# A graph layer and an expert layer on one core: shorter first steps in the last stage, and chunks between the parts of the first layer norm

### What does this kernel compute?

```python
# x: (12500, 256); 212,500 edges src -> dst with a weight each, sorted by dst
# first: graph layer on layernorm(x)
support = feature @ W1
out = segment_sum(w * support[src], dst) + support
out = relu(batchnorm(out) * gamma + beta)
out = out @ W2
x = x + segment_sum(w * out[src], dst) + out
# then: 8 experts, the best two of each row, on t = layernorm(x)
probs = softmax(t @ router_w.T)
rw, re = top_k(probs, 2);  rw = rw / max(rw.sum(-1), 1e-12)
y = t
for e in range(8):
    h = gelu(t @ w1[e] + b1[e])
    y = y + combine[:, e] * (h @ w2[e] + b2[e])
x = x + y
```

### Which lines change?

The first superblock of four blocks becomes two superblocks of two blocks, so that there are 28 steps' worth of superblocks instead of 27; `ROWS`, which groups stores to `h2`, keeps the same block boundaries. In a step without experts four chunks are placed after each part of `first`. The eight weight pieces are split within the two blocks of step 0, and the rows of superblock 1 are loaded ahead of the second expert weights.

```diff
-SBS = [(b, SB) for b in range(0, NB - 2 * SB, SB)] + [(b, 2) for b in range(NB - 2 * SB, NB, 2)]
+SBS = [(b, 2) for b in range(0, SB, 2)] + [(b, SB) for b in range(SB, NB - 2 * SB, SB)] + [(b, 2) for b in range(NB - 2 * SB, NB, 2)]
-ROWS = {4: 0, 9: 5, 14: 10, 19: 15, NS - 1: 20}
+ROWS = {5: 0, 10: 6, 15: 11, 20: 16, NS - 1: 21}
+WAT = [(2, 5, 8, 11), (5, 9, 13, 17)]
@@ moe_order
         for _ in nxt:
-            pass
+            for _ in range(4):
+                tick()
         for _ in flow[0]:
             pass
@@ build
-        small = sb("small", [P, 968])
+        small = sb("small", [P, 640 + 12 * NS])
@@ sp_last
             rows(0, B.Zb[0], zsrc, ld_z[0])
+            rows(1, B.Zb[1], zsrc, ld_z[1])
             e.wait_ge(wsp, 2 * WP)
@@
                     if t >= 4:
                         e.wait_ge(st_o[t % 4], 32 * (t // 4))
-                    rows(t, B.Zb[t % 4], zsrc, ld_z[t % 4])
+                    if t >= 2:
+                        rows(t, B.Zb[t % 4], zsrc, ld_z[t % 4])
@@ dve_last, chunks
-                        if t == 0 and k % 9 == 8:
-                            weights(2 * b + k // 9)
+                        if t == 0 and k in WAT[b]:
+                            weights(WP * b + WAT[b].index(k))
```

More of the change, by code:

```diff
@@ L1976, in dve_general_edges @@
                     k = TG * w + t
-                    e.wait_ge(etr, 12 + k + 1)
+                    e.wait_ge(etr, 16 + k + 1)
                     e.tensor_copy(to[w][:, t * PG:(t + 1) * PG, :],
```

### Where does the old version spend its time?

One profiled execution on the slowest core, in us unless ns is written; L12 is line 12 of the kernel. 1 busy time (PEld: TensorE's weight loads), 2 busy tenths in 40 slices (PEclk: granted clock), 3 DMA queues, 4 the chain that ended last, 5 costly groups with the idle time before them and its releaser, 6 DMA issues.

```text
span 4469.4 us, 89063 instructions
## 1 busy us (share of the span) xinstructions
PE 3842.3 (86%) x28089; PEld 3372.7 (75%) x28089; DVE 3647.4 (82%) x10223; ACT 3213.0 (72%) x6844; POOL 2929.4 (66%) x3137
## 2 busy tenths in 40 slices
PE   1688888888878898897679899989999999999998
PEld 1688878888867777776358788778878887788888
DVE  8798888889868888887558888888888888888886
ACT  3699888899977777776346666666666667666665
POOL 0366666667755665662777777777777777777761
PEclk6799999999989999999569999999999999999999
DMA  9798888888888989886434444444444444444331
GB/s 263 274 326 323 323 315 316 315 322 295 292 313 300 312 307 303 310 309 218 146 108 118 122 119 124 116 122 124 119 121 116 127 116 121 117 127 117 114 99 34
DMA packets 325083, 912.00 MB, mean 204 GB/s; under 512 B 49977, under 2 KB 136082, under 8 KB 322114
## 3 DMA queue, kind: packets, MB, share of 16 engines
q0 software_dynamic: 150336, 475.32, 32.2%
q1 hardware_dynamic: 172106, 417.55, 28.7%
q10 hardware_dynamic: 2172, 13.35, 0.9%
HBM read 575.92 MB, written 330.10 MB: 203 GB/s over the span
## 4 chain that ended last, share of the span: by engine, by line
PE 42%; DVE 18%; DMA 14%; ACT 10%; issue 7%; POOL 6%; SPq 1%; ACTq 0%; DVEq 0%; POOLq 0%
PE ps L1613 8%; PE ps L1634 7%; DMA X<-h,tabT 6%; PE ps L1364 5%; POOL X L1436 5%; DMA msgd<-A,tabT 4%; PE ps L1503 3%; ACT A L908 3%; DVE S L1310 3%; DVE low L1314 2%; DMA L<-msgd 2%; PE ps L843 2%; PE ps L1104 2%; PE ps L1507 2%; PE ps L812 2%
## 5 line engine op out<-in xcount | busy, mean ns | idle before, releaser
L1436 POOL DMA_INDIRECT X<-h,tabT x1530 | 1505.8, 984 | 553.9 <-issue 361.3
L908 ACT ACTIVATE A<-ps,A 128x256 f32<-128x256 f32 x1856 | 743.5, 517 | 77.6 <-PE ps L844 75.5
L959 POOL DMA_INDIRECT msgd<-A,tabT x464 | 563.6, 1215 | 337.8 <-ACT A L908 234.7
L1485 ACT ACTIVATE gH<-X,tabT 128x256 fp32r<-128x256 f32 x1020 | 497.3, 504 | 360.4 <-DMA X<-h,tabT 340.3
L1464 DVE SCALAR_TENSOR_TENSOR gL<-X,tabT,gH 128x256 fp32r<-128x256 f32 x1020 | 487.6, 478 | 152.9 <-ACT gH L1485 151.7
L843 PE MATMUL ps<-winH,DT 128*128 128x256 f32 x1856 | 512.7, 308 | 50.3 <-issue 38.5
L1452 DVE TENSOR_SCALAR s<-iota,tabT 128x125 fp32r<-128x125 f32 x1700 | 549.6, 337 | 0.8
L844 PE MATMUL ps<-winL,DT 128*128 128x256 f32 x1856 | 472.7, 286 | 0.0
L1505 PE MATMUL ps<-gH,s 128*125 128x256 f32 x1134 | 369.0, 327 | 95.9 <-ACT gH L1485 74.8
L843 PEld LDWEIGHTS ps<-winH,DT 128*128 128x128 f32 x1856 | 361.8, 195 | 67.4 <-issue 53.8
L1715 ACT ACTIVATE ps<-ps,b1T 128x500 f32<-128x500 f32 (+1 forms) x432 | 264.4, 612 | 162.6 <-PE ps L1613 160.6
(11 more groups left out here) (314 smaller groups left out, 11215.4 us busy)
## 6 DMA issues: line engine op xcount, KB each, us to landing
L<-msgd SPq DMA_DIRECT2D x300, 520.0 KB, 6.0
L<-msgd SPq DMA_DIRECT2D x100, 650.0 KB, 5.9
A<-sbd SPq DMA_DIRECT2D x58, 805.0 KB
msgd<-A SPq DMA_DIRECT2D x100, 390.0 KB
X<-h,tabT POOLq DMA_INDIRECT x1530, 2.8
winR<-h SPq DMA_DIRECT2D x116, 128.0 KB
A<-in_x SPq DMA_DIRECT2D x10, 1120.0 KB
h<-A ACTq DMA_DIRECT2D x10, 1120.0 KB
```

The lines of the kernel that those rows point to most:

```text
L908: e.activation(M[:, n, 0:F], psum[4 + v % 4][:, (n % 2) * F:(n % 2 + 1) * F], ACT.Identity, scale=M[:, n, F + 2:F + 3]).then_inc(evc, 1)
L959: e.indirect_dma_start(msgd, bass.IndirectOffsetOnAxis(ap=idxI[g % 4][:, t:t + 1], axis=0), msg[g % 3][:, t * 4 * RW:(t + 1) * 4 * RW], No ...
L1436: e.indirect_dma_start(B.G[c % GRL], None, h2, bass.IndirectOffsetOnAxis(ap=tab3[:, c, 0:1].bitcast(I32), axis=0)).then_inc(gatl[c % GRL], 16)
L1485: e.activation(B.gH[c % HR2][:, :], B.G[c % GRL], ACT.Identity, scale=w_).then_inc(g_hi, 1)
```

### How long did it take before?

| what | value |
|---|---|
| time, median of 3 runs | 4461.8 us (4460.33 to 4470.79) |
| time of the profiled execution | 4471.23 us |
| its span | 4469.4 us |
| TensorE (PE) busy | 3842.3 us, 86% |
| VectorE (DVE) busy | 3647.4 us, 82% |
| ScalarE (ACT) busy | 3213.0 us, 72% |
| GpSimd (POOL) busy | 2929.4 us, 66% |
| mean granted clock of TensorE | 0.932 |
| first gather of the last stage | at 2125.85 us |
| last gather of the last stage | at 4377.39 us |

### What did the forecast say?

The prediction took GpSimd's gathers to set the pace for most of the last stage. From 4461.8 us it took off 6.5 for the gather stall and added 1 for an extra dense-layer step: about 4456 us, range 4446 to 4466.

### Faster or slower?

The kernel needs nearly the same time, 0.18% more.

| | before | after |
|---|---|---|
| time, median of 34 runs each | 4466.74 us (4455.97 to 4481.82) | 4475.22 us (4461.52 to 4484.37) |
| ratio, with its 95% interval | | 1.0018 [1.0012, 1.0024] |
| time of the profiled execution | 4471.23 us | 4474.94 us |

The changed kernel is slower by 0.18%, about 8 us. Measured over 34 runs, the kernel before has a median of 4466.7 us; the 4461.8 us given ahead of the prediction came from three of them. Besides the edits in the diff, the changed kernel has another count at one semaphore wait of VectorE, in a path of the program that neither profile shows running.

What follows compares the result with a forecast made beforehand.

Steps and rivals of the forecast that it cites:

- The gathers of GpSimd set the pace of the last stage: Most of the last stage: gathers go one per 1.28 us, so expert work moved forward fills TensorE's spare time without advancing gathers.
- The one stall of the gathers: First layer norm of the last stage: gathers stand 6.5 us behind a chunk's matmul; removing this saves 6.5 us at the end.
- Nothing near the end changes: End of the last stage: the last steps keep the same blocks, so no change there.
- The extra step: Stage before the last, sharing the table of steps: one more small step of its dense layer adds about 1 us.
- The denser splitting of the expert weights: Eight splittings fall into 36 chunks instead of 72; VectorE has room, the second weight load may hold it some microseconds.
- the expert work beside 72 chunks: Two blocks of expert work beside 72 chunks could overload TensorE at clock 0.50 until the clock rises.
- The rival way to a slower kernel: TensorE overloads at clock 0.50, the ring fills, a 10 to 15 us stall: about 4470 us; no separate chance given.
- The sum is 4461.8 - 6.5 + 1: Whole kernel: starting time, minus the removed gather stall, plus the dense layer's added small step, about 4456 us.
- The base of 4461.8 us: Time of the kernel before, from which the forecast subtracted 6.5 us and added 1 us.

### Why was the prediction wrong?

The prediction said 4456 us, 6 us faster; the kernel is about 8 us slower, and 4475.2 us lies outside the range of 4446 to 4466. It gave 0.79 to a change within 0.3%, and the change of 0.18% is within, but on the other side: a loss of about 12 us that it did not see outweighed a gain of about 7 that it did. The main cause is a line of the diff that looks like bookkeeping. A small tile grew from 968 to 976 columns, and the 100 KB per partition of `acc`, the tile of all 12,500 rows, allocated behind it, slid from a start at a multiple of 256 bytes to 32 bytes past one. With that one edit in the kernel before and nothing else, the kernel took 4464.7 us against 4458.6 (ratio 1.0015 [1.0004, 1.0026]); with the changed kernel padded back to a multiple of 256, it took 4458.2 us against the same 4458.6 (0.9992 [0.9981, 1.0004]), and not 0.18% more. With every tile behind the small one shifted but `acc`, the read stage took 796.3 us and the stores 52.7; the kernel before had 797.8 and 51.8, the changed kernel 804.4 and 58.2.

- *The gathers of GpSimd set the pace of the last stage, and TensorE's spare time is worth nothing.* This held. After the change 1,401 gathers were again issued between 2400 and 4200 us, and none waited over 0.3 us up to 4200 us.
- *The one stall of the gathers, 6.5 us behind TensorE at the first layer norm, vanishes and the end inherits it.* This held in size. The four executions with the new last stage have no stall, and the stage takes 2339.2, 2336.6, 2336.2 and 2333.1 us; the four with the old one have a stall of 6.3 to 6.5 us and take 2342.6 to 2345.3 us. The means differ by 7.3 us. With the change made in the last stage alone the whole kernel was 6.0 us faster, ratio 0.9986 [0.9974, 0.9998]. Of the reasons given, the four chunks between the parts of the norm were not needed: with them taken out, the kernel took 4457.1 us against 4458.2 and no stall came back. That half the blocks in the norm is enough by itself was not tried apart from the other edits.
- *Nothing near the end changes.* It held: the three long waits of the gathers behind TensorE after 4230 us are there before and after (15.71, 15.42 and 3.71 us from one gather to the next, then 15.35, 15.39 and 3.58).
- *The extra step costs about 1 us.* Nearly right: 0.5 to 2 us in the batch norm and the stores. The medians of the kernels with and without it differ by 5.6 us, with overlapping intervals, so a little more can't be excluded.
- *The denser splitting of the expert weights stays within the slack, and so does the expert work beside 72 chunks.* Both held: no gather after the first waited over 0.3 us up to 4200 us. The rival way to a slower kernel, a stall of 10 to 15 us at the low clock, did not show.
- *The sum is 4461.8 - 6.5 + 1.* Here it failed: for the stages ahead of the last it had only the 1 us of the extra step, and the moved addresses, put at nothing without a reason, were the largest term. They cost 4 to 6 us in the stores: 57.8 us shifted by 32 bytes and 56.4 by 64, against 51.8, 51.9 and 52.7 with `acc` at a multiple of 256; with the extra step 58.2 against 53.6 and 54.7. In the read stage they cost about 7 us: 801.9, 802.5 and 804.4 us in the three executions with `acc` off its place, 792.6 to 798.0 in the five with it at a multiple of 256, so the two groups do not overlap. Together that is about 12 us by the traces. The timed runs with the shift alone put it lower, at 6.7 us (1.8 to 11.6), so its size is known less well than its presence. With 12, -7 and 0.5 to 2 the sum is 5 to 7 us slower, against 8.5 measured.
- *The base of 4461.8 us.* It was the median of three executions; 34 give 4466.7. Of the 19.2 us between forecast and time, 4.9 are this.

Why these two stretches: each moves all of `acc` in rows of 1 KB, the stores nothing else and the read stage beside its larger loads, while the DMA engines are busy for 0.87 and 0.89 of the time, and the first gather waits for the last store (64.9 us before, 70.2 in the changed kernel). The packets into `acc` rose from 74 to 84 ns in the mean, and 12,500 x 10 ns over 16 engines is 8 us of each engine's time, about what the read stage lost. The packets of the stores explain only part of their loss: the time of all packets over 16 engines rose from 45.0 to 47.6 us in the changed kernel and to 48.6 with the shift alone, 2.6 and 3.6 us, while the stretch grew by 6.4 and 6.0. Where the rest arises is not shown. The Trainium skill, in "DMA: Bandwidth & Descriptors", section "How a descriptor splits into AXI transactions", says that transactions start at multiples of 256 bytes and that a descriptor which starts between them costs extra beats. The runs agree in that starts 32 and 64 bytes past a multiple of 256 both cost; a start 128 bytes past, which would tell 256 from 128 as the boundary, was not tried. By that rule, a row of 1,024 B that starts 32 B past needs 5 transactions and 33 beats instead of 4 and 32, which as an estimate is 3% more by beats and 25% by transactions; against the kernel before, the traces with this shift have 12% and 15% on the way in and 6% and 8% on the way out. At 64 B past the rule gives 5 transactions and 34 beats, as an estimate, but the packets on the way in took less than at 32 B past, 77 ns against 83 and 84, so neither count gives the size.

### What carries over to other kernels?

Read each changed tile size as a change of every address behind it, and where a stretch is bound by DMA, compute the start of its large tiles before and after, modulo 256 bytes. When a trace shows a loss in a stage whose program did not change, compare packet durations by size: here they pointed at `acc` before any experiment, and the experiments bore it out. For an effect of a few microseconds, cut both traces at events and compare stage by stage, since the total moves by more than that from run to run.

### What did the runs show of the hardware?

- A start of 32 or 64 bytes past a multiple of 256 lengthened loads of 1 KB rows into SBUF from 71 to 74 ns up to 77 to 84 ns, and stores from 57 ns up to 60 to 62 ns. The median store packet stayed at 46 ns; the slowest tenth began at 79 to 85 ns with `acc` at a multiple of 256 and at 95 to 105 ns off it.
- Longer packets do not always cost time. In the last stage the 1 KB packets took 54 to 55 ns with the tiles at their old places modulo 256 and 60 to 61 ns with them moved by 32 bytes, but with the DMA engines busy for 0.40 to 0.42 of the time and the gathers setting the pace the stage was no longer (2343.6 us before, 2342.9 with the shift alone).
- Not all packets are lengthened. The 1 KB row loads of the first stage, whose buffers went from a multiple of 256 to 32 past as well, took 58 ns before and 57 ns after, with the DMA engines busy for 0.86 of the time. So a high share does not tell which packets suffer; why these are spared was not tried.
- TensorE's granted clock stood at 0.50, its lower level of 1.2 GHz, for the first 100 us of the last stage before the change (66.0 us busy in 103). In the changed kernel, with expert work from an earlier step on, it was 0.80 in the mean between 2228 and 2266 us instead of 0.59, and the gathers, not TensorE, still set the pace.
